# The tables of a second attention, made at four places of the first loop pass instead of one

**Trace summary.** The page is one execution under the profiler, slowest core; times in us unless marked ns, Lnnn a source line. Parts: engine busy times, 40 slices in busy tenths (PEclk is TensorE's granted clock), DMA queues, the critical chain, the costliest instruction groups (busy, mean ns, idle before and its releaser), DMA issues. The chain is left out here.

```text
span 814.2 us, 33677 instructions
## 1 busy us (share of the span) xinstructions
PE 702.3 (86%) x13537; PEld 525.0 (64%) x13537; DVE 643.7 (79%) x1671; ACT 521.1 (64%) x1037; POOL 539.6 (66%) x534
## 2 busy tenths in 40 slices
PE   7879999999998888988999899877899889969880
PEld 3656676776676666766667667654466566759870
DVE  6778898898898778989999998887699798337650
ACT  4555787787787776778778777852465356526540
POOL 5747787887887877887888788843100057727773
PEclk9798999999999999999999999997999989979995
DMA  8941000000000100001000003000000023346530
GB/s 226 315 123 33 2 0 0 0 0 0 0 0 3 31 19 18 17 15 28 14 16 14 19 23 105 2 3 1 0 2 0 1 85 118 118 136 177 151 91 15
DMA packets 46981, 39.17 MB, mean 48 GB/s; under 512 B 12506, under 2 KB 42660, under 8 KB 46908
## 3 DMA queue, kind: packets, MB, share of 16 engines
q1 hardware_dynamic: 42812, 28.69, 13.1%
q0 software_dynamic: 4096, 9.50, 3.4%
HBM read 20.22 MB, written 18.46 MB: 48 GB/s over the span
## 5 line engine op out<-in xcount | busy, mean ns | idle before, releaser
L900 POOL TENSOR_TENSOR logit<-logit,top 128x1024 f32<-128x1024 f32 x128 | 243.6, 1903 | 36.7 <-DVE top L744 36.6
L623 ACT ACTIVATE probT<-probT_ps 128x512 f32<-128x512 f32 x256 | 139.2, 595 | 88.7 <-PE probT_ps L465 87.8
L744 DVE TENSOR_REDUCE top<-logit 128x16 f32<-128x1024 f32 x128 | 155.9, 1218 | 3.3
L465 PE MATMUL probT_ps<-cst,logit 128*128 128x128 f32 x1024 | 140.7, 281 | 9.8 <-ACT logit L618 8.7
L465 PEld LDWEIGHTS probT_ps<-cst,logit 128*128 128x128 f32 x1024 | 112.0, 142 | 44.0 <-issue 35.8
L618 ACT ACTIVATE logit<-logit 128x1024 f32<-128x1024 f32 x128 | 135.8, 1061 | 1.2 <-POOL logit L900 1.2
L478 PEld LDWEIGHTS out_ps<-v_bd,probT 128*32 128x32 f32 x8192 | 84.0, 111 | 64.5 <-issue 47.5
L478 PE MATMUL out_ps<-v_bd,probT 128*32 128x18 f32 x8192 | 97.4, 188 | 20.9 <-ACT probT L623 8.5
L1150 POOL DMA_INDIRECT slots<-record,place_i x48 | 46.6, 971 | 93.7 <-DVE record L1470 79.4
L870 POOL TENSOR_SCALAR k_bd<-k_sb,cst 128x512 f32<-128x512 f32 x128 | 86.6, 695 | 3.9 <-ACT k_sb L591 1.7
L452 PE MATMUL score_ps<-k_bd,q_sb 32*64 32x256 f32 x2048 | 77.3, 396 | 10.7 <-issue 6.7
(11 more groups left out here) (220 smaller groups left out, 1214.6 us busy)
## 6 DMA issues: line engine op xcount, KB each, us to landing
slots<-empty SPq DMA_DIRECT2D x1, 7224.0 KB, 31.8
dense_y<-slots SPq DMA_DIRECT2D x56, 129.0 KB
ctx_in<-in_ctx SPq DMA_DIRECT2D x16, 256.0 KB, 2.8
w<-in_L_ffn_W SPq DMA_DIRECT2D x16, 128.0 KB, 2.7
out<-x_all SPq DMA_DIRECT2D x4, 256.0 KB, 2.8
out<-dense_y POOLq DMA_INDIRECT x56, 2.6
cst<-in_cst SPq DMA_DIRECT2D x1, 852.0 KB, 6.7
slots<-record,place_i POOLq DMA_INDIRECT x48, 2.7
```

The source lines that it names most:

```text
L465: mm = pe.transpose(probT_ps[:, m, :], logit[2 * w + t][:, 2 * m:2 * m + 2, :], ident)
L623: act.activation(probT[t][:, 4 * half:4 * half + 4, :], probT_ps[:, 4 * half:4 * half + 4, :], ACT.Copy).then_inc(s_pTe, 1)
L744: dve.tensor_reduce(top[2 * w + t][:, :], logit[2 * w + t][:, :, :], AX.X, ALU.max).then_inc(s_top, 1)
L900: pool.tensor_tensor(logit[2 * w + t][:, :, :], logit[2 * w + t][:, :, :], top[2 * w + t][:, :].unsqueeze(2).to_broadcast([P, HEADS, SEQ]) ...
```

**Old kernel.**

- time, median of 3 runs: 814.8 us (814.49 to 817.77)
- the profiled execution's own time: 816.31 us
- its span in the profile: 814.2 us
- busy: TensorE, VectorE, GpSimd, ScalarE: 86%, 79%, 66%, 64%
- mean granted TensorE clock: 0.957

**Computes.**

```python
sym = even_odd[:, None] * Wsym                      # a row added to every odd position
query = (concat([q, sym]) @ Wq + bq)                # so the bias of q, k, v has an even and an odd value
bias = distance_scale * log1p(dist) + parity_strength * (1.0 - 2.0 * parity) - dist / exp(localization_length)
logits = (logits + bias) / sqrt(D)
weights = softmax(where(mask, logits, finfo.min))
attn = einsum('bhqk,bkhd->bqhd', weights, value)
x = x + attn @ Wo + bo
```

**Modification.** The instructions of `cross_tables` are put into four functions, in the same order. Each is called in one of the first pass's four steps, behind the second maximum and ahead of the division of the previous step's output. The call at the end of the pass is gone. No instruction is added, and no wait is changed.

```diff
-            def cross_tables():
+            def cross_columns():
                 dve.tensor_copy(rows[:, :], rows32[:, :]).then_inc(s_rows, 1)
                 dve.wait_ge(s_tab, 2)
                 dve.tensor_copy(x_col[:, 0, :], b_col[:, 3:5]).then_inc(s_xcol, 1)
                 dve.tensor_tensor(x_col[:, 1, :], b_col[:, 3:5], sym_col[:, :], ALU.add).then_inc(s_xcol, 1)
                 dve.wait_ge(s_xcol, 2)
                 dve.tensor_scalar(xq_col[:, :], x_col[:, :, 0], HD ** -0.5, None, ALU.mult).then_inc(s_xcol, 1)
+
+            def cross_split():
                 dve.tensor_copy(split[:, :, 0, :], tab[:, :, :]).then_inc(s_split, 1)
                 ...
                 dve.tensor_copy(split[:, :, 1, :], rem1[:, :, :]).then_inc(s_split, 1)
+
+            def cross_rest():
                 dve.wait_ge(s_split, 3)
                 dve.tensor_tensor(rem2[:, :, :], rem1[:, :, :], split[:, :, 1, :], ALU.subtract).then_inc(s_split, 1)
                 dve.wait_ge(s_split, 4)
                 dve.tensor_copy(split[:, :, 2, :], rem2[:, :, :]).then_inc(s_split, 1)
 
+            def cross_distance():
                 dve.wait_ge(s_xba, 2)
                 dve.reciprocal(sc[:, 1:2], sc[:, 0:1]).then_inc(s_xbias, 1)
                 ...
@@
                     add_bias(n, h, 1, b, par, att)
                     maximum(n, h, 1)
+                    if first and att == 0:
+                        if u == 0:
+                            cross_columns()
+                        elif u == 1:
+                            cross_split()
+                        elif u == 2:
+                            cross_rest()
+                        else:
+                            cross_distance()
                     if started:
                         normalise_out(n - 1)
                     if h == 1 and att == 1 and not (static and b == BLOCKS):
                         final_stats(b - BLOCKS - 1)
-                if first:
-                    cross_tables()
```

**After the run.**

| | before | after |
|---|---|---|
| time, median of 20 runs each | 815.74 us (814.40 to 817.99) | 813.01 us (809.84 to 817.90) |
| span of the profiled execution | 814.2 us | 810.4 us |
| mean granted TensorE clock | 0.957 | 0.971 |

The two profiled executions differ by more, 3.8 us of span: 2.5 us of it stand at the last row maximum, near 540 us, and the rest arises behind it.

The account below looks back on a forecast made before the run. The prediction took a chain running to the end, VectorE and TensorE both about 90% busy. Terms 3.1 and 1.7 us sum to 4.8, taken as 4.4: 810.4 us, range 808.8 to 813.9.

Parts of the forecast that it names:

- the right mechanism: End of first pass: the tables hold VectorE 3.7 us, delaying the residual; TensorE stands idle 3.11 us until it frees `out_ps`.
- too large a sum: Gap removed, 3.1 us, plus faster clock behind it, 1.7 us: 4.8 us, of which 4.4 us was taken.
- The step that failed: End of first pass: residual ends near 58.4 us, so TensorE goes on at 58.73 instead of 61.84, saving 3.1 us.
- The second term: Behind the gap: if the clock no longer falls, two value products and the projection before the next reciprocal give 1.7 us.
- 0.4 us off its sum: Whole kernel: since the clock may fall elsewhere, 4.4 us was taken instead of the summed 4.8 us.
- That nothing is added: First pass: parts of about 0.7, 1.1, 0.7 and 1.3 us fit into VectorE's existing waits for TensorE, adding nothing.
- The risk named: Context loads moved to 40 to 55 us: TensorE's issue stalls might outgrow the gain, about 816 us; chance of slower 0.04.

**Why the forecast had the right mechanism and too large a sum.**

**What the gain is.** The forecast said that the tables, 3.7 us in one piece at the end of the first pass, kept VectorE from the residual (the addition to x) that TensorE waited for, and that this delay runs on to the end. That held. With the change the value product (`out_ps` from `v_bd` and `probT`) that had waited 3.11 us for the residual no longer waits, and the lead of about 3 us that the row maxima have by 92 us is still there at 465 us. With a filler of three memsets put where the tables had stood, the time was back at 0.9998 of the kernel before (0.9984 to 1.0012), and the wait at 3.44 us. The change measured 0.9969, about 2.5 us.

**The step that failed** was that TensorE would go on with this product at 58.73 us instead of 61.84, worth 3.1 us. It went on at 60.56, so this term was 1.28 us. Of the missing 1.83 us, 0.32 are the later end of a stall on issue (TensorE idle, with nothing in the profile that it waits for) in the value product before that one (53.19 instead of 52.87), and 1.51 are behind that stall: the scores took 1.96 us instead of 1.12 and the transposes 1.89 instead of 1.09, with the granted clock at 0.68 from 53.4 to 58.7 us, where it had been 1.00. The forecast took the stalls and the clock of the old timeline over unchanged. But TensorE came to that point 0.58 us earlier (51.20 instead of 51.78), and the block of instructions that it needed came later. One packet of the instruction queue moved at that time, in the kernel after (kind, packets, MB, share of 16 engines, 50.7 to 52 us):

```profile
q1 hardware_dynamic: 248, 0.15, 51.2%
q8 instruction: 1, 0.02, 5.6%
```

In the kernel before a like packet ran from 50.51 to 51.47 us, here from 50.73 to 51.89. TensorE went on 1.40 and 1.30 us after its end. So it was in every execution profiled that has this stall, seven of eight: it stands behind the fourteenth of the 64 matmuls of the product, and it ended 1.30 to 1.49 us after the packet had landed. In the eighth, the changed kernel without other transfers in the first pass, the packet had landed 4.4 us before TensorE began that product, and there was no stall. The Trainium skill, "Runtime: NRT & Kernel Launch", section "Instruction fetch mechanics", says that engines are fed in blocks of 16 KiB and that crossing a block is mostly hidden. The size agrees with the page of the profile (47 packets, 0.77 MB on that queue); the hiding does not hold in this pass, where two stalls took 3.15 and 1.99 us, and the measurement decides.

How the 1.83 us is made up differs from one execution to the next. In a kernel with the same first pass and a filler behind it the stall ended later still, at 53.68 us, but the clock stayed at 1.00, and the transposes ahead of the product in question began 0.81 us behind the timeline that the forecast had taken over (58.45 against 57.64), not 1.90 (59.54). The later end of the stall is in both executions, the fall of the clock in only one of them.

**The second term held**: the clock behind the gap, forecast at 1.7 us. From the value product to the next reciprocal it was 4.16 us before (61.84 to 66.00) and 2.52 after (60.56 to 63.08), 1.64 us less. The sum 1.28 + 1.64 = 2.92 us is the lead that the row maxima show. The forecast took 0.4 us off its sum because the clock might fall elsewhere: it named the risk and, by this execution's 1.51 us, made it almost four times too small.

**That nothing is added** was wrong too, without a cost here. The four parts were counted at 3.8 us in waits of VectorE that exist anyway. They took 8.3 us: in three of them an instruction of 0.15 to 0.28 us lasted 1.80 to 1.88 us, until GpSimd's subtraction beside it ended. At the old place GpSimd stood idle for 6.83 us, so no table instruction was held there. The Trainium skill, "SBUF — State Buffer", section "Who interferes with whom", says that a VectorE copy or cast in a two-port mode and GpSimd shut each other out, and that whoever issues first has the shared ports for the whole instruction; a VectorE instruction with two SBUF inputs contends with a GpSimd instruction that reads SBUF. The three durations agree: the copy, the cast and the instruction with two inputs each lasted until the subtraction ended. With the columns in the second step instead of the first, the reciprocal came 1.18 us earlier, yet the ratio was 0.9983 (0.9972 to 0.9994), no better: TensorE's stall in the value product grew to 2.70 us. So the hold of the columns did not set this result, and behind the other two VectorE waited 1.99 and 1.09 us for TensorE's scores in any case.

**What made the parts fit** was TensorE's stalls, and these came mostly from the transfers. With the 7.2 MB fill of `slots` in DRAM, the transfer of the split biases and the context loads put off past the first pass, the changed kernel's stalls on issue between 34 and 54 us fell from 5.8 to 0.3 us and the clock stayed at 1.00; the time was 0.9919 of the kernel before (0.9903 to 0.9935). The kernel with the tables in one piece was at 0.9925 (0.9910 to 0.9940) then, so that by the times the change's gain can't be told there; in the two profiled executions its lead was 1.7 to 2.0 us instead of 3.0. VectorE, held by GpSimd, had become the engine that TensorE waits for (1.8 and 0.9 us).

**The risk named**, slower by the context loads moved ahead, did not decide the outcome. Moved ahead alone, in the kernel before, they came with a stall of 3.39 us instead of 1.09, in one execution. Put back late in the changed kernel, they left a stall of 1.82 us, the clock's fall, and a ratio of 0.9963 (0.9951 to 0.9976), which is not told apart from 0.9969. The loads alone are not what kept the gain small. The fill still ran in that kernel; no run of the changed kernel puts off the fill alone.

**Still open**: what sets the moment at which the packet with TensorE's instructions starts, and so how much of an earlier start the stall takes back. From 50.0 to 50.6 us, just ahead of it, the other transfers took 78.3% of the DMA engines in the kernel after and 8.0% in the kernel before; that they held the packet back fits, but is not shown.

**What to carry to other kernels.**

Time saved ahead of a stall is worth only what the stall leaves of it: before carrying the old gaps and the old clock over into the sum, ask whether the gap's end moves with the work or stays where a transfer or a block of instructions puts it. A wait that looks free for small VectorE instructions can be used up by a single one of them if GpSimd is in a long instruction on SBUF at that moment (here 1.8 us instead of 0.15 to 0.28); look at GpSimd's row at the new place, not at the durations from the old one. And measure two covers together: here the waits that hid the parts were themselves made largely by transfers, and without those the split was worth less, 1.7 to 2.0 us in the profiled executions and 0.6 us, not told from nothing, in the medians.

**What the hardware showed that was not expected.**

- A VectorE instruction on 2 elements per partition lasted 1.85 us instead of 0.15 beside a GpSimd subtraction of 1.90 to 2.01 us. Which instruction is hit depends on where the subtraction starts: the SCALAR_TENSOR_TENSOR of the distance table in one run, the TENSOR_TENSOR two instructions behind it, with 1.87 us, in another.
- A 7.2 MB fill of DRAM that no engine waits for in this stage, together with the small transfers behind it, cost about 6 us in the kernel before (ratio 0.9925 with them put off) and about 4 us in the changed kernel (0.9919 instead of 0.9969). From 30 to 57 us the fill was the only bulk transfer of the kernel before. Its stalls on issue from 34 to 54 us fell from 4.7 to 1.5 us, and the granted clock, 0.83 from 34 to 54 us in the kernel before, was 1.00 there in both kernels without it.
- TensorE's stall on issue behind the fourteenth matmul of one value product ended 1.30 to 1.49 us after a packet of 16 KB on the instruction queue had landed, in seven executions of seven kernels.
- A stall on issue was followed by half clock in one run and not in another: behind 1.82 us the scores took 2.01 us, behind 2.36 us (the run with the filler) 1.12 us. What the clock follows was not settled.
